# Five-step base statistics, a third term on GpSimd and a 7.5-step chunk pitch in a fused convolution and block-fit kernel

## What was changed

The base work of a row block is done by VectorE in five steps (4, 5, 9, 11 and 12 steps after its load) instead of two (5 and 6), its quantization by ScalarE in step 2 instead of 4; the arithmetic is the same, in another order. The addition of the third coefficient goes from VectorE, where it followed the first of GpSimd's two products, to GpSimd, behind both of them. The ring of differences has three places instead of two. Row blocks follow each other after 30 steps instead of 31, chunks after 7.5 instead of 7.75, and the first chunk comes 18 steps behind its row block's load instead of 12.

```diff
-XR, HR, YR, OR, RR, DR = 7, 4, 3, 2, 3, 2
+XR, HR, YR, OR, RR, DR = 7, 4, 3, 2, 3, 3
...
-BASE0, BASE_LEAD = 16, 12
+BASE0, BASE_LEAD = 16, 18
 CHUNK0 = BASE0 + BASE_LEAD
-BLOCK_STEPS = 31
+BLOCK_STEPS = 30
...
-                if stage_of(BASE_AT, t, 6) is not None:
-                    store_base(BASE_AT[t - 6])
-                if stage_of(BASE_AT, t, 7) is not None:
-                    store_stats(BASE_AT[t - 7])
+                if stage_of(BASE_AT, t, 5) is not None:
+                    store_base(BASE_AT[t - 5])
+                if stage_of(BASE_AT, t, 13) is not None:
+                    store_stats(BASE_AT[t - 13])
...
                     nc.gpsimd.tensor_tensor(out=pix(cp[:, 1]), in0=pix(ca[:, 1]), in1=wide(st[:, C2, :]), op=ALU.mult
                                             ).then_inc(c_term2, 1)
+                    pool.wait_ge(c_term1, k + 1)
+                    pool.wait_ge(c_third, k + 1)
+                    nc.gpsimd.tensor_tensor(out=pix(cp[:, 0]), in0=pix(cp[:, 0]), in1=wide(st[:, 15, :]), op=ALU.add
+                                            ).then_inc(c_term3, 1)
...
-                if stage_of(BASE_AT, t, 4) is not None:
-                    j = BASE_AT[t - 4]
+                if stage_of(BASE_AT, t, 2) is not None:
+                    j = BASE_AT[t - 2]
...
         def base_sums(j):
             dve.wait_ge(b_quant, j + 1)
...
+            for ch in range(2):
+                sums(b, lb[:, ch, :], ab[:, ch])
+                sums(b, HI[:, ch, :], ab[:, ch], ALU.max)
+                sums(b, LO[:, ch, :], ab[:, ch], ALU.min)
+            tt(b, pb[:, 2, :, :], ab[:, 0, :, :], ab[:, 1, :, :], ALU.mult)
+
+        def base_squares():
+            tt(b, pb[:, 0:2, :, :], ab[:, :, :, :], ab[:, :, :, :], ALU.mult)
+            sums(b, S12, pb[:, 2])
+            for i in range(2):
+                sums(b, S11[:, i, :], pb[:, i])
+
+        def base_spreads():
...
+        def base_inverse():
...
+        def base_stats():
...
-                tt(link, C3, V, U, ALU.subtract)
+                nc.vector.tensor_tensor(out=C3, in0=V, in1=U, op=ALU.subtract).then_inc(c_third, 1)
             if chunk_at(t, 7) is not None:
                 k = chunk_at(t, 7)
-                dve.wait_ge(c_term1, k + 1)
-                tt(link, pix(cp[:, 0]), pix(cp[:, 0]), wide(C3), ALU.add)
+                dve.wait_ge(c_term3, k + 1)
                 dve.wait_ge(c_term2, k + 1)
                 tt(link, cp[:, 0, :, :], cp[:, 0, :, :], cp[:, 1, :, :], ALU.add)
...
+                if stage_of(BASE_AT, t, 4) is not None:
+                    base_sums(BASE_AT[t - 4])
                 if stage_of(BASE_AT, t, 5) is not None:
-                    base_sums(BASE_AT[t - 5])
-                if stage_of(BASE_AT, t, 6) is not None:
-                    base_small(BASE_AT[t - 6])
+                    base_squares()
+                if stage_of(BASE_AT, t, 9) is not None:
+                    base_spreads()
+                if stage_of(BASE_AT, t, 11) is not None:
+                    base_inverse()
+                if stage_of(BASE_AT, t, 12) is not None:
+                    base_stats()
                 chunk_sums(t)
```

More of the change, by code:

```diff
@@ L419, in main_stage @@
     c_term2 = sem("c_term2")
+    c_third = sem("c_third")
+    c_term3 = sem("c_term3")
     c_err = sem("c_err")
@@ L824, in _ @@
         ML, K3, KEEP = 8, 9, 10
+        S11, S12 = tb[:, 0:2, :], tb[:, 2, :]
+        HI, LO = tb[:, 4:6, :], tb[:, 6:8, :]
+        BB, BU, BV, BM, BT, BN = tb[:, 8:10, :], tb[:, 11, :], tb[:, 12, :], tb[:, 13, :], tb[:, 14, :], tb[:, 15, :]
+        B11, B12, BF = tb[:, 16:18, :], tb[:, 10, :], tb[:, 18:20, :]
+        b = base_link
         def base_sums(j):
             dve.wait_ge(b_quant, j + 1)
-            SQ, HI, LO = tb[:, 0:3, :], tb[:, 4:6, :], tb[:, 6:8, :]
             if j:
                 dve.wait_ge(b_stored, 48 * j)
-            tt(base_link, pb[:, 0:2, :, :], ab[:, :, :, :], ab[:, :, :, :], ALU.mult)
@@ L832, in base_sums @@
-            tt(base_link, pb[:, 2, :, :], ab[:, 0, :, :], ab[:, 1, :, :], ALU.mult)
             for ch in range(2):
[L834 to L845, removed]
+                sums(b, lb[:, ch, :], ab[:, ch])
@@ L846, in base_small @@
+                sums(b, HI[:, ch, :], ab[:, ch], ALU.max)
[7 more added lines that the diff above has]
+        def base_spreads():
             tt(b, HI, HI, LO, ALU.subtract)
             ts(b, HI, HI, lsb, None, ALU.mult)
-            ts(b, F, HI, 1e-6, None, ALU.is_lt)
@@ L849, in base_small @@
[L849 to L868, removed]
@@ L869, in base_small @@
-            ts(b, lb[:, ML, :], M, lsb2, None, ALU.mult)
-            tt(b, lb[:, K3, :], NM, M, ALU.add)
+            ts(b, BF, HI, 1e-6, None, ALU.is_lt)
+            tt(b, BU, BF[:, 0, :], BF[:, 1, :], ALU.mult)
+            ts(b, lb[:, KEEP, :], BU, -1.0, 1.0, ALU.mult, ALU.add)
+            tt(b, BB, lb[:, S, :], lb[:, S, :], ALU.mult)
+            stt(b, B11, BB, -1.0 / 64, S11, ALU.mult, ALU.add)
+            tt(b, BU, lb[:, 0, :], lb[:, 1, :], ALU.mult)
+            stt(b, B12, BU, -1.0 / 64, S12, ALU.mult, ALU.add)
@@ new lines, in base_inverse @@
+        def base_inverse():
+            tt(b, BU, B11[:, 0, :], B11[:, 1, :], ALU.mult)
+            tt(b, BV, B12, B12, ALU.mult)
+            tt(b, BU, BU, BV, ALU.subtract)
+            ts(b, BM, BU, 0.0, None, ALU.is_equal)
+            tt(b, BU, BU, BM, ALU.add)
+            b(nc.vector.reciprocal(BV, BU))
+            ts(b, BT, BM, -1.0, 1.0, ALU.mult, ALU.add)
+            tt(b, BV, BV, BT, ALU.mult)
+            ts(b, BN, BT, 1.0 / 64, None, ALU.mult)
+        def base_stats():
+            tt(b, lb[:, 4, :], BV, B11[:, 1, :], ALU.mult)
+            tt(b, lb[:, 7, :], BV, B11[:, 0, :], ALU.mult)
+            for i in (5, 6):
+                stt(b, lb[:, i, :], BV, -1.0, B12, ALU.mult, ALU.mult)
+            ts(b, lb[:, ML, :], BM, lsb2, None, ALU.mult)
+            tt(b, lb[:, K3, :], BN, BM, ALU.add)
@@ L871, in base_small @@
             for ch in range(2):
-                tt(b, lb[:, 2 + ch, :], lb[:, ch, :], NM, ALU.mult)
+                tt(b, lb[:, 2 + ch, :], lb[:, ch, :], BN, ALU.mult)
             nc.vector.memset(sc[:, 0:1], 0.0).then_inc(b_laid, 1)
```

## The computation

```python
x: (16, 16, 512, 512) float32
x = conv2(relu(conv1(x, w1) + b1), w2) + b2 + x          # 3x3, same padding
x_left = pad(x[..., :W - 1], left 1)
xc = x - x_left
In_max = abs(xc).max()
x1 = part_quant1(xc, In_max, 8)                           # round(xc / lsb) * lsb
d1 = 8x8 blocks of x1[0]                                  # image 0 alone: Wb, Hb, 16, 64
a1, a2 = d1[:, :, 0:1], d1[:, :, 1:2]
a_base = concat([a1, a2, ones])
flat = (a1.max - a1.min < 1e-6) & (a2.max - a2.min < 1e-6)
ATA = a_base @ a_base.T; ATA = eye(3) where det(ATA) == 0
r1 = part_quant1(a_base.T @ (inv(ATA) @ a_base @ d), In_max, 8)
rr = where(((d1 - r1) ** 2).sum(-1) <= 10.0, r1, d1); rr = where(flat, d1, rr)
return rr (broadcast over the 16 images) + x_left
```

## The kernel as it stood

| | |
|---|---|
| time, median of 3 runs | 5077.2 us (5072.47 to 5080.62) |
| the profiled execution: time, span | 5085.51 us, 5081.8 us |
| TensorE matmul busy | 4939.9 us, 97% |
| VectorE busy | 4356.8 us, 86% |
| ScalarE busy | 2629.8 us, 52% |
| GpSimd busy | 2959.6 us, 58% |

### One profiled run, no edit

The page is one execution under the profiler, slowest core; times in us unless marked ns, Lnnn a source line. Parts: engine busy times, 40 slices in busy tenths (PEclk is TensorE's granted clock), DMA queues, the critical chain, the costliest instruction groups (busy, mean ns, idle before and its releaser), DMA issues. The chain is left out here.

```text
span 5081.8 us, 61221 instructions
## 1 busy us (share of the span) xinstructions
PE 4939.9 (97%) x21032; PEld 3971.7 (78%) x21032; DVE 4356.8 (86%) x3631; ACT 2629.8 (52%) x2481; POOL 2959.6 (58%) x1088
## 2 busy tenths in 40 slices
PE   6999999999999999899999999999999999999998
PEld 5787777878787877677788888888888888888886
DVE  4678888898889888999878888888888888888876
ACT  3455555555555555555555555555555555555553
POOL 2244444444444446677767666676766666667665
PEclk8999999999999999999999999999999999999999
DMA  3576666666665656666678888888888888888864
GB/s 97 150 184 176 176 175 157 160 154 162 158 158 149 163 143 170 167 174 170 171 225 249 265 256 257 260 261 253 258 263 258 253 261 254 261 259 250 264 175 129
DMA packets 675321, 1032.48 MB, mean 203 GB/s; under 512 B 207034, under 2 KB 272570, under 8 KB 675002
## 3 DMA queue, kind: packets, MB, share of 16 engines
q1 hardware_dynamic: 673184, 1028.34, 71.8%
q10 hardware_dynamic: 1818, 0.14, 0.0%
HBM read 546.32 MB, written 403.88 MB: 187 GB/s over the span
## 5 line engine op out<-in xcount | busy, mean ns | idle before, releaser
L648 POOL TENSOR_TENSOR xl_a<-xt_a,xh_a 128x1024 fp32r<-128x1024 f32 x584 | 1465.3, 2509 | 1998.3 <-ACT xh_a L703 1990.8
L781 PE MATMUL P<-xh_a,w1hn 128*128 128x512 f32 x3456 | 1375.0, 398 | 74.9 <-ACT P L711 70.7
L960 DVE TENSOR_TENSOR diff_a<-yt_a 128x1024 f32<-128x1024 f32 x584 | 1365.5, 2338 | 70.3 <-DMA d_scratch<-diff_a 67.8
L781 PE MATMUL P<-hh_a,w2hn 128*128 128x512 f32 x3456 | 1369.2, 396 | 8.7 <-DMA hl_a<-hl_a 4.9
L783 PE MATMUL P<-xl_a,w1hn 128*128 128x512 f32 x3456 | 1371.0, 397 | 0.0
L785 PE MATMUL P<-hh_a,w2ln 128*128 128x512 f32 x3456 | 1369.7, 396 | 0.0
L785 PE MATMUL P<-xh_a,w1ln 128*128 128x512 f32 x3456 | 1367.1, 396 | 0.0
L783 PE MATMUL P<-hl_a,w2hn 128*128 128x512 f32 x3456 | 1365.5, 395 | 0.0
L711 ACT ACTIVATE P<-P,bias,keep 128x1024 f32<-128x1024 f32 x576 | 677.6, 1176 | 1271.4 <-PE P L785 912.2
L658 POOL TENSOR_TENSOR ot_a<-yt_a,rt_a 128x1024 f32<-128x1024 f32 x365 | 1199.1, 3285 | 104.1 <-DVE yt_a L952 103.8
L720 ACT ACTIVATE P<-P,bias,keep 128x1024 f32<-128x1024 f32 x576 | 678.0, 1177 | 1067.9 <-PE P L785 1067.9
(11 more groups left out here) (114 smaller groups left out, 1694.1 us busy)
## 6 DMA issues: line engine op xcount, KB each, us to landing
xt_a<-in_x SPq DMA_DIRECT2D x1168, 192.0 KB, 3.4
out<-ot_a SPq DMA_DIRECT2D x730, 192.0 KB, 2.8
fy_a<-y_scratch SPq DMA_DIRECT2D x96, 1024.0 KB, 5.8
out<-fy_a SPq DMA_DIRECT2D x96, 1024.0 KB, 5.4
y_scratch<-yt_a SPq DMA_DIRECT2D x438, 192.0 KB, 2.7
xt_a<-in_x SPq DMA_DIRECT2D x1168, 64.0 KB, 3.1
rt_a<-rr_scratch SPq DMA_DIRECT2D x365, 192.0 KB, 3.3
hh_a<-hh_a SPq DMA_DIRECT2D x576, 66.0 KB, 2.4
```

What stands on the lines that cost most here:

```text
L648: nc.gpsimd.tensor_tensor(out=data(xl, s % 2), in0=xt[:, s % XR, :, :], in1=data(xh, s % 2).bitcast(F32), op=ALU.subtract).then_inc(x_spli ...
L781: nc.tensor.matmul(out, wh[:, k, :], high[:, slot, at:at + W], start=False, stop=False, skip_group_check=True)
L960: nc.vector.tensor_tensor(out=diff[:, d, :, :], in0=yt[:, i, :, 1:W + 1], in1=yt[:, i, :, 0:W], op=ALU.subtract).then_inc(y_diff, 1)
```

## Timing with the edit

Run time stayed within half a per cent, up by 0.18%.

The changed kernel took 5087.4 us (median; 5080.4 to 5093.2) beside 5078.1 us of the kernel before (5072.5 to 5083.9): a ratio of 1.0018, with a 95% interval of 1.0012 to 1.0025. It is slower by 9 us, where 45 us less were forecast. The profiled execution took 5089.8 us, with a span of 5086.2 us; that of the kernel before took 5085.5 us, 7 us above its median, so the two traces lie closer together than the medians.

What follows compares the result with a forecast made beforehand. TensorE was taken to bound the kernel. Four fifths of 56 us of row-block stops, 45 us, were counted as won and the third term's move as about nothing, giving 5032 us, range 5008 to 5060 us.

Steps and rivals of the forecast that it cites:

- TensorE stops where VectorE's extra work delays the seed of the first convolution: Until 2500 us, TensorE's few stops come where the seed waits for the hidden layer's low part, behind VectorE's base work.
- the 56 us to be won: Row-block stops of TensorE: 41 us for seven blocks to 1950 us, about 9 plus some 6 us for the eighth.
- the 45 us: Gain counted for base work in five steps: four fifths of the 56 us of row-block stops.
- a few microseconds at a time: Base work in five steps, short enough for three half-steps of TensorE work before the seed to absorb; 45 us won.
- inside the slack: Before 1950 us, VectorE's 4.5 instead of 3.0 us behind GpSimd's first product was to cost nothing.
- nothing is won or lost behind 1950 us: Third term's move, where VectorE is nearly full and TensorE idles some 25 us by 2490 us: about nothing either way.
- The rival named: VectorE and GpSimd waiting in a chunk's seventh step: 80 us lost, about 5100 us; chance of over 0.2% slower 0.08.

## Review

### Why the prediction was wrong

The kernel became 9 us slower (5078.1 to 5087.4 us) because the third coefficient's addition, moved to GpSimd, gave back 31 us where it was forecast to cost about nothing, and because everything else in the change (the base work in five steps, the third place for differences, the new pitch and the later first chunk, not run apart) won 22 us where 45 us were forecast. With that addition alone back on VectorE the changed kernel took 5056.3 us; with that addition alone moved to GpSimd in the kernel before it took 5125.7 us, 47.5 us more.

- **That TensorE stops where VectorE's extra work delays the seed of the first convolution: right.** With the third term back and the nine spread operations one step earlier, TensorE waited 0.2 us in all from 200 to 1950 us, and the kernel took 5033.6 us. That is 45 us less than before, as counted for the base work, but not in the arrangement of the change, and all of it ahead of 1950 us: some 15 of the 56 us to be won were put behind it, and none of those came. So the agreement with the 45 us is in part luck.

- **That the five parts of base work are "a few microseconds at a time", so that four fifths of the stops go: wrong for the third part, nine small spread operations in step 9 behind the row block's load.** In step 9 GpSimd also does the products of an earlier chunk. Five of the nine each lasted until a GpSimd operation beside them ended, 9.2 us instead of about 1 us; with the third term back on VectorE it was three, 4.9 us. Moving the nine to step 8 then saved 23 us. The duration was taken from the count of the operations and not from what runs beside them. The trace before already showed it: of three small operations of one form, two took 0.16 us each, and the third, beside GpSimd, took 2.41 us.

- **That 4.5 instead of 3.0 us behind GpSimd's first product is "inside the slack" before 1950 us, and so costs nothing: the step that failed most.** VectorE now waits for two products and an addition on GpSimd instead of one product. The second product and the addition were sized about right (1.95 and 1.98 us, forecast 1.95 and 2.5), but what follows was put at nothing: the wait stands ahead of the low part, and the sum of the two products, which comes right behind it, now falls beside GpSimd's next operation. In a chunk away from base work VectorE waited 5.71 us and the sum took 3.42 us, 9.1 us in front of the low part. Before, the means were 1.85 us of wait, 2.96 us of addition and 1.46 us of sum, 6.3 us. That is 2.9 us more, 0.9 us by the longer wait and 2.0 us by the longer sum, and 0.7 us of it reached TensorE in such a chunk. From 600 to 1950 us, 9 waits of up to 7.2 us became 25 of up to 1.9 us, with nearly the same sum (25.9 and 24.5 us).

- **That nothing is won or lost behind 1950 us: wrong.** TensorE did 2134 matmuls from 1950 to 2500 us instead of 2171, which is 8.6 us. With the third term back it did 2173, and with the third term on GpSimd but VectorE's wait and sum behind the low part 2159. So most of this loss, too, goes with the place of the wait.

- **How the 31 us divide between the wait and the operation** is known roughly. With the wait and the sum moved behind the low part, and the same three GpSimd operations, the kernel took 5073.1 us: the place of the wait is worth 14 us, and then no ordinary chunk stopped TensorE before 1950 us. The other 17 us stay with the operation on GpSimd, mostly at the row blocks, where it stretches five small operations instead of three. An addition on GpSimd that nobody waited for, with the third term on VectorE, cost 21 us (5076.9 us), of which 4 us fell in the first 200 us, ahead of any chunk; it was longer than the third term (2.63 us on average instead of 1.98), and VectorE kept its own addition, so it does not measure what the moved operation costs by itself.

- **The two effects hide each other.** With the third term on GpSimd, freeing the nine spread operations won about 2 us (5087.4 to 5085.1 us, hardly clear of noise); VectorE then waited for GpSimd in 20 chunks instead of 14; with the third term on VectorE it won 23 us (5056.3 to 5033.6 us). Moving the term back won 31 us with the spread operations in step 9 and 51.5 us with them in step 8 (5085.1 to 5033.6 us).

- **The rival named, a stop of 2 to 3 us in each of 32 chunks:** the mechanism was the right one, VectorE and GpSimd held each other up in the chunk's seventh step. The stops in ordinary chunks were 0.7 us, and the total was 31 us in place of 80.

VectorE did get less to do: its busy time fell from 4356.8 to 4310.5 us. It bought nothing, since from 700 to 1950 us its wait for GpSimd ahead of the sum rose from 33.3 to 79.9 us.

The Trainium skill, on the page SBUF — State Buffer, says under "Reading the diagram" that VectorE and GpSimd share one pair of ports, that a VectorE operation contends for it in a two-port mode or with two SBUF inputs (the latter only against a GpSimd operation that reads SBUF), and that whichever starts first holds it for the whole instruction. The traces agree: VectorE's additions of two SBUF tensors went from 1.22 to 3.42 us and small operations on two from 0.17 to 2.40 us beside GpSimd, while the maximum, which reads one tensor, stayed at 1.21 us, and the low part, which reads PSUM and SBUF, at 1.22 us. Where VectorE's sum started first, by 0.05 us, it took 1.23 us and GpSimd's operation 3.46 us instead of 2.41.

### What to carry to other kernels

An operation handed from a busy engine to an idler one is worth its duration only if the busy engine does not wait for the result and its other work is not lengthened beside it: look at what stands in the program order behind that wait, and at which engine needs that next. When small operations are spread over steps, choose the steps by what the neighbouring engine does in them; a 0.2 us operation beside a 2 us one can cost the 2 us. And test the parts of a change apart and together, since one loss can hide another: about 2 us or 23 us for the same edit here.

### What the runs showed of the hardware that was not expected

A chain of small VectorE operations beside back-to-back GpSimd operations goes at one or two small operations per GpSimd operation: 1.14, 1.88, 1.88, 1.90 and 2.40 us for operations of 0.16 to 0.23 us, each ending with the GpSimd operation beside it, with one unstretched (0.17 us) between the last two. GpSimd was hardly delayed in return: its products took 1.96 us each there, as the shorter ones elsewhere (1.95 us).
